# An LSTM in one launch: bias loaded already spread, x of eight steps in fp32, block pairs from step 26, and the preparation shared out anew

## What was changed

- The host hands the bias over spread to 128 x 512, and it is loaded as such; the products that spread it are gone. The warm-up products behind it are 16 x 4 of 192 columns, not 24 x 4 of 64.
- The x of step 7 too is multiplied in fp32, and its bank is rescaled as that of step 6 (NX32). TensorE therefore first needs the halves of wx at the x of step 8.
- ScalarE makes the last two of the eight pieces of wx_hi. Its means of wh, the first means of x, the pieces of wh_hi and VectorE's of wx_lo and wh_lo are placed anew in steps 0 to 4.
- Pairs begin at step 26 (TS), and X_DUE, which says how far the x products have to be after each step, is stretched to match.
- The 13 means of x that are left are taken in nine steps, one or two in each, not two in each of seven; the weight sums of the pairs follow two steps later.

```diff
--- before.py
+++ after.py
@@ -28,13 +28,13 @@
     XC = KC * B
     T = NF + xT.shape[1]
     NS = P // B
-    G = bias.shape[1] // NS
+    G = bias.shape[1]
     HS = G // 4
     C = 2
     U = 6
     YS = 6
     H2 = G // 2
-    TS = 24
+    TS = 26
     Q0 = TS // C
     LOOP0 = 5
     LOOP1 = 20
@@ -43,7 +43,7 @@
     TW = KC // 2 * NS * H2
     AHEAD = 5
     N32 = 6
-    NX32 = 7
+    NX32 = 8
     NA = 24
     W = NS * G
     XM = 8
@@ -54,10 +54,10 @@
     XU = 3 * KC
 
     X_DUE = [XU * (t + AHEAD + 1) for t in range(N32)]
-    X_DUE += [X_DUE[-1] + 1042 * (t - N32 + 1) // 100 for t in range(N32, TS - 4)]
+    X_DUE += [X_DUE[-1] + 1058 * (t - N32 + 1) // 100 for t in range(N32, TS - 4)]
     X_DUE += [X_DUE[-1] + 7, XU * TS]
-    OPEN = 24
-    ZC = 64
+    OPEN = 16
+    ZC = 192
     halves = [slice(0, HS // 2), slice(HS // 2, HS)]
     TINY = 2.0 ** -48
     EXPONENT = 0x7F800000
@@ -103,9 +103,6 @@
         warm = sb("warm", [P, 1])
         z = [ctx.enter_context(nc.psum_tensor(f"z{i}", [P, G], fp32)) for i in range(U)]
         spare = ctx.enter_context(nc.psum_tensor("spare", [P, G], fp32))
-
-        bias_row = w_lo[0][0:1, 0:2 * W].bitcast(fp32)
-        ones = y[0:1, 0, 0:B]
         x_by_kc = x_all[:, 0:NF * XC].rearrange("p (k t b) -> p k t b", k=KC, t=NF)
 
         w_scale = [scl[:, 0:1], scl[:, 1:2]]
@@ -121,9 +118,6 @@
         w_loaded = [[sem(f"w{n}_loaded{kc}") for kc in range(KC)] for n in "xh"]
         wx_first = sem("wx_first")
         x_first = [sem(f"x_first{i}") for i in range(2)]
-        ones_set = sem("ones_set")
-        bias_whole = sem("bias_whole")
-        bias_spread = sem("bias_spread")
         x_loaded = [sem(f"x_loaded{n}") for n in range(NX)]
         stored = [sem(f"stored{i}") for i in range(YS // C)]
 
@@ -178,6 +172,7 @@
         w_scale_ready = sem("w_scale_ready")
         scales_ready = sem("scales_ready")
         w_hi_ready = [sem("wx_hi_ready"), sem("wh_hi_ready")]
+        wx_hi_rest = sem("wx_hi_rest")
         w_lo_ready = [sem("wx_lo_ready"), sem("wh_lo_ready")]
 
 
@@ -202,7 +197,7 @@
 
         def split_count(t):
 
-            return 1 + (t - NX32 + 1) // C
+            return 1 + t // C - NX32 // C
 
         block = ctx.enter_context(nc.Block())
 
@@ -219,7 +214,7 @@
                 sp.dma_start(out[:, bass.ds(it * U + u, C), :],
                              y[:, u:u + C, :]).then_inc(stored[u // C], 16)
 
-            sp.dma_start(bias_row, bias).then_inc(bias_loaded, 16)
+            sp.dma_start(bias_raw[:, :], bias).then_inc(bias_loaded, 16)
             sp.dma_start(x_by_kc[:, 0, :, :], x0[:, 0, :, :]).then_inc(x_first[0], 16)
             first_kc, loaded_kc = (v.rearrange("p (j c) -> p j c", j=NS) for v in (wx[:, 0, :], w32[0][:, 0:W]))
             sp.dma_start(loaded_kc[:, :, 0:H2], first_kc[:, :, 0:H2]).then_inc(wx_first, 16)
@@ -272,8 +267,6 @@
                     elif i < 2 * KC:
                         product_kc(u, x_lo, w_hi[0], u * XC, i - KC, False)
                     else:
-                        if t == NX32:
-                            pe.wait_ge(w_lo_ready[0], NP // KC * (i - 2 * KC + 1))
                         product_kc(u, x_hi, w_lo[0], u * XC, i - 2 * KC, False)
 
             def h_part(t, u, k):
@@ -344,12 +337,6 @@
                 for j in range(NS):
                     mm = pe.matmul(z[i][j * B:(j + 1) * B, :], zeros[:, 0:B], zeros[:, 0:G], start=True, stop=True)
                 mm.then_inc(opened, 1)
-            pe.wait_ge(ones_set, 1)
-            pe.wait_ge(bias_loaded, 16)
-            for j in range(NS):
-                mm = pe.matmul(z[U - 1][j * B:(j + 1) * B, :], ones, bias_row[:, j * G:(j + 1) * G], start=True,
-                               stop=True)
-            mm.then_inc(bias_whole, 1)
 
             for k in range(OPEN):
                 for j in range(NS):
@@ -406,7 +393,9 @@
                         mm.then_inc(x_whole, 1)
                 else:
                     if t + AHEAD == NX32:
-                        pe.wait_ge(w_hi_ready[0], NP)
+                        pe.wait_ge(w_hi_ready[0], NP - 2)
+                        pe.wait_ge(wx_hi_rest, 2)
+                        pe.wait_ge(w_lo_ready[0], NP)
                     while t < TS - 2 and done < X_DUE[t]:
                         x_part(done // XU, done // XU % U, done % XU, 1)
                         done += 1
@@ -504,6 +493,12 @@
                 nc.scalar.activation(x_hi[:, t % U * XC:(t % U + n) * XC], x_all[:, t * XC:(t + n) * XC], ACT.Copy,
                                      scale=x_scale[r]).then_inc(xs_hi, 1)
 
+            def wh_mean(kc):
+
+                act.wait_ge(w_loaded[1][kc], 16)
+                nc.scalar.activation(w_hi[1][:, kc * W:(kc + 1) * W], w32[1][:, kc * W:(kc + 1) * W], ACT.Abs,
+                                     scale=1.0 / W, accum_out=w_magn[1][:, kc:kc + 1]).then_inc(wh_magn_ready, 1)
+
             def wh_half(first, end):
                 for p in range(first, end):
                     s = slice(p * PIECE, (p + 1) * PIECE)
@@ -534,17 +529,16 @@
                 nc.scalar.activation(x_abs[:, :], x_all[:, n * XM * XC:(n + 1) * XM * XC], ACT.Abs,
                                      scale=1.0 / (XM * XC), accum_out=x_magn[:, n:n + 1]).then_inc(x_magn_ready, 1)
 
-            act.wait_ge(bias_whole, 1)
-            nc.scalar.activation(bias_raw[:, :], z[U - 1][:, :], ACT.Copy).then_inc(bias_spread, 1)
-            act.wait_ge(bias_spread, 1)
+            act.wait_ge(bias_loaded, 16)
             for i in range(U):
                 act.wait_ge(opened, i + 1)
                 seed(i, 1.0)
-            for kc in range(KC):
-
-                act.wait_ge(w_loaded[1][kc], 16)
-                nc.scalar.activation(w_hi[1][:, kc * W:(kc + 1) * W], w32[1][:, kc * W:(kc + 1) * W], ACT.Abs,
-                                     scale=1.0 / W, accum_out=w_magn[1][:, kc:kc + 1]).then_inc(wh_magn_ready, 1)
+            for kc in range(KC - 1):
+                wh_mean(kc)
+            act.wait_ge(w_scale_ready, 1)
+            for p in range(NP - 2, NP):
+                s = slice(p * PIECE, (p + 1) * PIECE)
+                nc.scalar.activation(w_hi[0][:, s], w32[0][:, s], ACT.Copy, scale=w_scale[0]).then_inc(wx_hi_rest, 1)
 
             unscale_reg = act.alloc_register("unscale_reg")
             for t in range(LOOP0 * U):
@@ -557,13 +551,11 @@
                 gates(t, t % U, 1.0 if t < N32 else unscale_reg,
                       None if t + 1 < N32 else h_scale[0 if t + 1 < NA else 1])
                 act.wait_ge(o_ready, t + 1)
-                if t == 1:
-                    act.wait_ge(wh_magn_ready, KC)
-                    act.wait_ge(w_scale_ready, 2)
-                    wh_half(0, 2)
-                    act.wait_ge(scales_ready, 1)
-                    x_half(NX32, 1, 0)
-                elif t >= 2 and t % C == 0 and t + U < TS:
+                if t == 0:
+                    wh_mean(KC - 1)
+                elif t == 4:
+                    wh_half(6, 8)
+                if t >= 2 and t % C == 0 and t + U < TS:
                     r = 0 if t + U < NA else 1
                     act.wait_ge(scales_ready, r + 1)
                     x_half(t + U, C, r)
@@ -575,21 +567,26 @@
                     act.wait_ge(scales_ready, r + 1)
                     seed(t % U, s_both[r])
                 if t == 0:
-                    for n in range(NXA):
+                    x_mean(0)
+                elif t == 1:
+                    for n in range(1, NXA):
                         x_mean(n)
+                    act.wait_ge(wh_magn_ready, KC)
+                    act.wait_ge(w_scale_ready, 2)
+                    wh_half(0, 1)
                 elif t == 2:
-                    wh_half(2, 4)
+                    wh_half(1, 4)
                 elif t == 3:
-                    wh_half(4, 7)
-                elif t == 4:
-                    wh_half(7, 8)
-                    for i in range(NX32 - N32):
-                        rescale(i)
-                if 5 <= t < 12:
-                    for n in range(NXA + 2 * (t - 5), min(NXA + 2 * (t - 4), NX)):
+                    wh_half(4, 6)
+                elif 4 <= t < 4 + NX32 - N32:
+                    rescale(t - 4)
+                if 5 <= t < 14:
+
+                    first = NXA + (3 * (t - 5) + 1) // 2
+                    for n in range(first, min(first + 1 + t % 2, NX)):
                         x_mean(n)
-                if 12 <= t < 20:
-                    t_half((t - 12) % 4, (t - 12) // 4)
+                elif 14 <= t < 22:
+                    t_half((t - 14) % 4, (t - 14) // 4)
 
                 k = t // C + 2 - Q0
                 if t % C == 0:
@@ -640,7 +637,6 @@
         @block.vector
         def _(dve):
             nc.vector.memset(zeros[:, :], 0.0).then_inc(zeros_set, 1)
-            nc.vector.memset(ones, 1.0).then_inc(ones_set, 1)
             nc.vector.memset(c[:, :], 0.0).then_inc(c_zeroed, 1)
```

(53 more changed lines are left out.)

## The program it belongs to

```python
xz = jnp.einsum('ntd,dk->ntk', x, Wx) + b      # x: 32 x 128 x 512, Wx: 512 x 2048

def step(carry, xz_t):
    prev_h, prev_c = carry
    z = xz_t + prev_h @ Wh                     # Wh: 512 x 2048
    ai, af, ao, ag = jnp.split(z, 4, axis=1)
    next_c = sigmoid(af) * prev_c + sigmoid(ai) * tanh(ag)
    next_h = sigmoid(ao) * jnp.tanh(next_c)
    return ((next_h, next_c), next_h)
_, hs = jax.lax.scan(step, (h0, c0), jnp.swapaxes(xz, 0, 1))   # 128 steps
return x + jnp.swapaxes(hs, 0, 1)
```

## The kernel as it stood

| | us |
|---|---|
| median of 3 runs | 668.59 (668.38 to 671.53) |
| the profiled execution, its own time | 668.94 |
| its span | 667.1 |
| TensorE (PE) busy | 653.9, 98% |
| VectorE (DVE) busy | 540.9, 81% |
| ScalarE (ACT) busy | 419.5, 63% |
| PE in the chain that ended last | 88% of the span |

### Its profile

The page is one execution under the profiler, slowest core; times in us unless marked ns, Lnnn a source line. Parts: engine busy times, 40 slices in busy tenths (PEclk is TensorE's granted clock), DMA queues, the critical chain, the costliest instruction groups (busy, mean ns, idle before and its releaser), DMA issues.

```text
span 667.1 us, 39004 instructions
## 1 busy us (share of the span) xinstructions
PE 653.9 (98%) x15992; PEld 432.4 (65%) x15992; DVE 540.9 (81%) x2462; ACT 419.5 (63%) x1475; POOL 3.6 (1%) x8
## 2 busy tenths in 40 slices
PE   9999999999999999999999999999999999999994
PEld 4334444456676777777777777777777777777762
DVE  4889789897888787888878888788887878888775
ACT  3667987666566665666656566665666656566552
POOL 0010000000000000000000000000000000000000
PEclk9999999999999999999999999999999999999999
DMA  8960000000000000000000000000000000000000
GB/s 337 411 276 10 19 18 10 19 18 12 19 21 11 16 16 16 8 16 16 8 16 16 16 8 16 16 8 16 16 9 15 16 16 8 16 16 8 18 19 17
DMA packets 14070, 25.98 MB, mean 39 GB/s; under 512 B 1473, under 2 KB 11073, under 8 KB 13121
## 3 DMA queue, kind: packets, MB, share of 16 engines
q1 hardware_dynamic: 14018, 25.25, 10.1%
HBM read 16.85 MB, written 8.39 MB: 38 GB/s over the span
## 4 chain that ended last, share of the span: by engine, by line
PE 88%; DVE 7%; ACT 3%; issue 1%; POOL 0%; DVEq 0%; ACTq 0%
PE z L247 49%; PE z L299 35%; PE z L260 2%; ACT x_abs L534 2%; DVE c L711 1%; PE z L367 1%; DVE c L700 1%; DVE ig L705 1%; DVE oT L733 1%; ACT ifo L446 1%; DVE wh L792 1%; DVE hT_hi L763 1%; DVE cT L716 0%; PE z L345 0%; ACT z L460 0%
## 5 line engine op out<-in xcount | busy, mean ns | idle before, releaser
L446 ACT ACTIVATE ifo<-z 128x128 f32<-128x128 f32 x256 | 71.7, 280 | 186.1 <-PE z L247 185.8
L299 PE MATMUL z<-wh,wx 128*32 128x256 f16 x4992 | 154.7, 273 | 0.0
L247 PE MATMUL z<-wh_hi,hT_hi 128*32 128x512 f16 x1952 | 148.7, 380 | 5.9 <-DVE hT_hi L763 5.9
L247 PE MATMUL z<-wh_lo,hT_hi 128*32 128x512 f16 x1952 | 148.4, 379 | 0.0
L299 PEld LDWEIGHTS z<-wh,wx 128*32 128x32 f16 x4992 | 136.2, 97 | 11.3
L700 DVE TENSOR_TENSOR c<-ifo,c 128x64 f32<-128x64 f32 x256 | 57.8, 226 | 85.3 <-ACT ifo L446 85.2
L247 PE MATMUL z<-wh_hi,hT_lo 128*32 128x512 f16 x1952 | 126.9, 379 | 0.0
L299 PE MATMUL z<-wx_hi,wx 128*32 128x256 f16 x2496 | 116.5, 273 | 0.0
L457 ACT ACTIVATE tanhcT<-cT 128x64 f32<-128x64 f32 x256 | 65.7, 257 | 37.7 <-DVE cT L716 32.7
L247 PEld LDWEIGHTS z<-wh_hi,hT_lo 128*32 128x32 f16 x1952 | 53.9, 97 | 51.5
L247 PEld LDWEIGHTS z<-wh_lo,hT_hi 128*32 128x32 f16 x1952 | 53.9, 97 | 51.5
(11 more groups left out here) (86 smaller groups left out, 761.1 us busy)
## 6 DMA issues: line engine op xcount, KB each, us to landing
out_y<-y SPq DMA_DIRECT2D x64, 128.0 KB, 1.7
x_all<-in_xT SPq DMA_DIRECT2D x15, 512.0 KB, 16.3
wh<-in_wh SPq DMA_DIRECT2D x4, 1024.0 KB, 16.9
wx<-in_wx SPq DMA_DIRECT2D x3, 1024.0 KB, 10.2
wx<-in_wx SPq DMA_DIRECT2D x2, 512.0 KB, 4.3
x_all<-in_x SPq DMA_DIRECT2D x1, 288.0 KB, 5.0
x_all<-in_xT SPq DMA_DIRECT2D x1, 128.0 KB, 19.7
x_all<-in_x SPq DMA_DIRECT2D x1, 96.0 KB, 2.0
```

Source lines behind the costliest of these rows:

```text
L247: mm = pe.matmul(z[u][j * B:(j + 1) * B, :], stationary[:, cols + kc * B:cols + (kc + 1) * B], moving[:, kc * W + j * G:kc * W + (j + 1) * ...
L299: mm = pe.matmul(z[u][j * B:(j + 1) * B, part * H2:(part + 1) * H2], a[:, first + i * B:first + (i + 1) * B], b(i, j), start=False, stop=True,
L446: nc.scalar.activation(ifo_if[:, :, s], z_if[:, :, s], ACT.Sigmoid, scale=unscale).then_inc(if_ready, 1)
```

## A guess before measuring

The prediction took TensorE to bound the kernel, so only its work and few gaps count. Its terms, 0.65 - 0.9 - 1.5 us with 0 for the x of step 7, gave -1.75 us: 666.8 us, range 665.0 to 668.6.

## On the chip

The edit hardly moved the run time (+0.23%).

The change made the kernel a little slower: 670.44 us (median of 20 runs, 669.10 to 672.12) against 668.97 us for the kernel before (20 runs beside them, 667.61 to 671.53). The ratio is 1.0023, with a 95% interval of 1.0013 to 1.0033. The forecast was 1.75 us faster, and 670.44 us lies above its range. The profiled execution took 671.73 us, its span is 669.9 us, and TensorE's mean granted clock is 0.996 in place of 0.998.

What follows compares the result with a forecast made beforehand.

Steps and rivals of the forecast that it cites:

- late cells in the first steps: Steps 0 to 3, more ScalarE work: cells 2 to 3 us late, early start lost to bias load, 672 us.
- The pair: One pair more by full products: 6,144 columns more on TensorE, +0.65 us.
- The start: Kernel start: without bias products work begins 0.9 us earlier and waits for no weights later, -0.9 us.
- The x of step 7: TensorE at step 7: 3.6 us of fp32 products replace 2.58 us of fp16 products plus a 0.99 us stall, 0.
- The means of x: Steps of 73 to 98 us: fewer means per step; with part of the 140 to 160 us gaps, -1.5 us.
- the forecast's two terms: One pair more by full products, +0.65 us, and fewer means of x per step with later pair preparation, -1.5 us.

## Review

### Why the change made it slower

**The main cause is a stall at steps 4 and 5, worth 1.9 us, and the sum had no term for it.** TensorE bounds the kernel, and the forecast counted only its work and the gaps that it already had. That step failed: the change also made gaps. In step 4 ScalarE makes the last two pieces of wh_hi first and x_hi of steps 10 and 11 after, so VectorE waited 1.79 us for x_hi and then did three pieces of wh_lo, 3.67 us. The cell of step 5, whose gates were there at 61.88 us, began at 64.34 us. TensorE ran out of x products and waited 1.76 us for the h of step 6. From step 5 to step 6 the gates went from 0.76 us early to 1.48 us late, a loss of 2.24 us. With x_hi moved ahead of the two pieces and nothing else altered, 1.88 us of it came back and stayed to step 126, and the time was 668.48 us, level with the 668.59 us of the kernel before beside it. The forecast did name late cells in the first steps as the way to a slower kernel. But it looked at steps 0 to 3, where the weight mean, the pieces of wx_hi and the later scales cost TensorE nothing, and priced it as unlikely.

**The other 0.36 us between steps 5 and 6 are a cost of the x of step 7 in fp32.** Its bank has to be rescaled, 0.64 us on ScalarE in step 5, ahead of two means of x. In the kernel with x_hi moved ahead, the h products of step 6 end at 66.74 us and the gates start at 67.20 us, when the second mean is through. In the kernel before, without that rescaling, the means were through in time. This is read from the traces and was not tested by itself; the forecast had no term for it.

**The last step lost its clock in about half of the executions.** In the profiled one the granted clock fell from full to half between 660 and 661 us, after TensorE had been idle for 2.50 us; the h products of step 127 took about 4.5 us from first start to last end instead of 2.8. The Trainium skill ("TensorE: Matmul & The Clock Gate", Part 1) has these two levels, 1.2 and 2.4 GHz, and a fall of the clock after idleness, and the trace agrees. In the kernel before 7 of 50 executions show a mean clock under 0.9975, in the kernel after 11 of 20. With 56 matmuls that nobody reads behind the h products of step 125 and 56 behind those of step 126 there were none in 12, and the median fell to 669.78 us, by 0.66 us. Of the 2.06 us that the last step of the profiled execution lost, 1.7 us are the clock: with x_hi moved ahead and nothing filled, the profile shows full clock to the end and a last step of 5.27 us, against 6.96 us. The other 0.4 us come with a stop of 0.33 us on VectorE between two operations of the cell of step 126. It stands in the profiles of the changed kernel and of the three made from it, and not in that of the kernel before, and it is why TensorE's idle stretch grew from 2.13 to 2.50 us. Why VectorE stops is open. That the longer stretch makes the clock fall more often was not tested by itself. The counts point that way: 12 of 70 executions of the three kernels whose profile has 2.12 or 2.13 us, 18 of 32 of the two that have 2.50 us. But the length alone does not decide it: with the spread bias alone, at the old program length, the clock fell behind 2.13 us, and with x_hi moved ahead it stayed full behind 2.50 us.

**The pair: +0.65 us forecast, 0.4 to 0.8 us measured.** The forecast charged 6,144 more columns for one pair more by full products. With the later start of the pairs alone the gates of step 126 came 0.37 us later against those of step 5, and the median rose 0.8 us, with an interval that just includes nothing. The columns cost less than forecast: 0.2 us by step 40, since part of the added products filled waits that the kernel had (TensorE's waits for h between 70 and 160 us are 0.8 us in place of 1.8). The size came near the forecast by luck: another 0.31 us are lost in step 120, where VectorE stops for 0.33 us, and 0.1 us comes back in the last steps, as it does with the spread bias alone.

**The start: -0.9 us forecast, -0.2 us at step 0.** The forecast had the work begin 0.9 us earlier and wait for no weights later. It did begin at 6.47 us, not 7.37, though in three more profiles of the same start it began at 6.51, 7.02 and 7.57 us. Its first 80 products also took less, 4.52 us in place of 5.68, at a granted clock of 1.00 in both; why is open. That it would wait for no weights was the wrong step. The second quarter of wx came at 12.47 us, when TensorE had waited 1.61 us for it. In the kernel before VectorE's reduction of that quarter could start at 10.12 us, and TensorE, not the load, was late. A delay of 0.65 us was worked out from 256 KB at 400 GB/s, and it was 2.4 us; other runs of the new start have it at 11.65 to 12.65 us, the old start at 10.12 and 10.43 us. The bytes do not explain that, and nothing here does. With the spread bias alone, at the old program length, the gates were 0.58 us early at step 0, and level with the kernel before at step 8: in the cell of step 7 VectorE stops for 0.34 us, which the kernel before does not do.

**The x of step 7: 0 forecast, -0.5 us measured by step 3** (gates from 0.24 us early at step 0 to 0.75 us early at step 3), before the 0.36 us above. The forecast set a stall of 0.99 us and 2.58 us of products against 3.63 us of products in fp32. From start to start the new products take 3.44 us (42.64 to 46.08 us): the 3.63 us run to the end of the last product, which overlaps the next group. The stall was undersized in the same way: in the kernel before 4.63 us lie between the start of the h products ahead of it (39.62 us) and the x products behind it (44.25 us), in the kernel after 3.43 us (39.21 to 42.64 us). So 1.20 us went and 0.86 us came, a gain of 0.34 us. Another 0.16 us lie in the group before, 3.59 us from start to start in the kernel before and 3.43 us after.

**The means of x: the direction was right, the size about 1.2 us in place of 1.5.** The forecast was that one mean and a half in a step in place of two, and the later preparation of the pairs, give 1.5 us. From step 6 to step 40 the gates of the kernel after went from 1.48 to 0.50 us late, -0.98 us; with the later pairs alone they went from 0.39 to 0.21 us early, +0.18 us. The difference, 1.16 us, is an estimate for this part, which was not run alone. The means left the chain of waits from step 7 on, as forecast. To step 24 the gates won 0.80 us, close to the 0.85 us that the forecast's two terms make together, but that is chance: with the later pairs alone nothing was lost before step 24.

By the gates of the two profiled executions this closes: -0.24 start, -0.52 to step 5, +2.24 between 5 and 6, -0.80 from 6 to 24, +0.01 from 24 to 126, +2.06 in the last step, so +2.75 us; their times differ by 2.79 us (671.73 against 668.94). The medians differ by 1.5 us, less than that, since the clock falls in only some executions. With x_hi moved ahead and the last waits filled the kernel took 667.51 us, ratio 0.9984 (0.9975 to 0.9993). So the rest of the change does bring a gain, 1.6 us by the medians and 1.1 us by the ratio. That this is close to the 1.75 us forecast is in part luck: the start brought 0.2 us and not 0.9, the x of step 7 brought 0.5 us and took 0.36, the means brought less, and the filling also keeps up a clock that falls in some executions of the kernel before.

### What to carry to other kernels

When a change re-orders side work on engines that are off the bound, list that work step by step with its durations and check two things for each step: that no engine waits for a piece that stands behind something less urgent, and that what lies ahead of the recurrent cell fits into the time that the bound engine can fill. One misplaced pair of 1.1 us pieces cost 1.9 us here, more than the 1.75 us that the whole change was to gain. A few matmuls that nobody reads, in the last waits, kept the clock up and narrowed the spread of the times (669.40 to 670.46 us in place of 669.10 to 672.12).

### What the runs showed of the hardware

- **The place of a loop's code can cost 18%.** With 40 fewer instruction pairs of TensorE ahead of its loop (64 warm-up matmuls in place of 96, and no bias products) the kernel took 787.6 us; with 104 warm-up matmuls it took 669.6 us. In the slow one TensorE stood still for 3.6 and 2.0 us in each pass from the second on, and the instruction queue moved 126 packets more, 9 for each of 14 passes, of 16 KB each (2.69 MB in 164). In the pass looked at closely the granted clock also went to half for 6.8 us; over the whole run its mean is 0.935. The Trainium skill ("Runtime: NRT & Kernel Launch", Instruction fetch mechanics) says that TensorE's instruction memory holds 2,048 instructions and is refilled in blocks of 16 KiB, 256 instructions each, and that a taken branch stalls when its target is not in the current window of two blocks. The body of this loop has 1,584 matmuls and weight loads, more than two such blocks, and in the kernel before it ran 15 passes with 38 packets in all and no such stop, so the window of two blocks does not agree with what is measured here. That the loop touches one block more or less with its place, and so fits into the whole memory or not, would fit, but no run here shows the memory itself.
- **The clock at the end is a matter of chance and of idleness.** The same kernel ran its last step at full clock in some executions and at half in others, with 1.3 us between the medians of the two groups (669.94 and 671.23 us); with x_hi moved ahead it was 667.60 and 669.37 us. By the profiled last steps the lower clock costs 1.7 us (6.96 against 5.27 us, and 6.58 against 4.90 us). It fell behind idle stretches of 2.50 and of 2.13 us, and stayed full behind others of the same lengths.
- **The start scatters by up to a microsecond.** With the same instructions up to there, the gates of step 0 came at 29.91 and 30.28 us in two profiles of the old start, and at 29.20, 29.74, 30.04 and 30.19 us in four of the new, always 17.54 or 17.55 us after VectorE could start on the second quarter of wx. Differences of a few tenths between two profiles are read from the step before the change acts, not from zero.
- **VectorE has short stops at fixed places of a program.** Between two operations of one cell it stands still for 0.31 to 0.34 us: in step 23 of the kernel before, in step 120 with the later pairs alone, in step 7 in both kernels with the spread bias alone, and in steps 120 and 126 in all four profiles of the changed kernel and those made from it. In steps 7, 120 and 126 the next gates come 0.31 to 0.38 us later for it. The profile shows no releaser outside VectorE, and the cause is open. When an edit changes VectorE's program, such a stop can appear in a step that the edit does not touch.
